# Layer 1's attention: one mask addition and one row of maxima per even step instead of two halves each

## The chip, the cores and the metric

One core of one Trainium2 chip. The metric is the device time of one execution in microseconds (us): the median over several runs. Engines are named as the profile names them: PE is TensorE (PEld its weight loads), DVE is VectorE, ACT is ScalarE, POOL is GpSimd, SP is SyncE, which issues most transfers.

## The reference

Eight sequences of 128 tokens and 512 features pass through two layers, each a gated cross attention and a gated feed-forward part. Layer 0's attention has 32 heads of 128 over 256 keys; its feed-forward part is a routed one with a shared path. Layer 1's attention is what the change touches: the rows are normalised, 32 query heads of 16 features in 8 groups of keys and values look at the 128 context rows of the same sequence:

```python
scores = jnp.einsum('bghnd,bgsd->bghns', query, key) / D_HEAD ** 0.5
scores = jnp.where(mask, scores, jnp.finfo(scores.dtype).min)
attention = jax.nn.softmax(scores, axis=-1)
out = jnp.einsum('bghns,bgsd->bghnd', attention, value)
...
return out @ w_out.T
```

The product with w_out is scaled by a gate and added to the rows. Layer 1's feed-forward part then picks one of eight experts for each token from a gate's logits and multiplies the token with that expert's matrix. All of it is float32; nearly every large product is made of three passes over a high and a low part of its operands.

## The kernel before

The stage of layer 1's attention runs from about 861 to 980 us. It has 16 steps k = 0 to 15 (QUADS1 = 16), two for each of the 8 sequences: b = k // 2, and k % 2 picks 16 of the 32 heads. A step's scores are 16 heads x 128 keys = 2048 columns on 128 partitions (the tokens). PE writes them into banks 0 to 3 of PSUM (`scores`, L1880). VectorE reads them in two halves of 1024 columns (two banks, 8 heads): `mask_add(k, half)` (L1466) adds the mask, one row of 128 repeated for each head, and writes to the tile `work`, which has room for two steps (k % 2); `maxima1(k, half)` (L1473) takes the maximum of each head into `max1`. GpSimd subtracts it in place (`shift1`, L795), ScalarE takes the exponential in place (`exp1`, L1067), both half by half. One step later PE transposes the exponentials (`probs_T`, L1895, into banks 4 and 5), ScalarE copies them to SBUF (`probs_copy`, L1063), and PE multiplies them with the values (`values`, L1908, into bank 6; a column of ones in the values gives the row sums). ScalarE copies bank 6 to `rows1(k)`, which is the last of the four 512-column pieces of the same step's scores in `work` (L1110 in one step, else L1123), PE transposes it back (`rows_back`, L1916), and VectorE divides by the sums (`rows`, L1480 and L1483).

Beside this, with b behind by two sequences, come the output rows of a finished sequence: transposed on PE (`rows_T`, L1929), rounded by ScalarE (`rowsT_high`, L1071), the low part subtracted on VectorE (`rowsT_low`, L1490), the product with w_out on PE (`rows_out`, L441 to L443), the residual and the normalisation's sums on VectorE (`residual1`, L1495, L1180 to L1182), then the rows transposed for the gate (`rows_of_X`, L1942; `normT_copy`, L1076), the gate's logits (`gate1`, L1955) and the choice of an expert (`choose`, L1418 to L1423). Expert matrices are loaded, converted on ScalarE (L1045) and split on GpSimd (L770) in the same steps.

There is no scheduler: each engine works through an order written out by hand, and semaphores link them. VectorE's loop over k (L1500 to L1534) has, in an even step: `choose` parts 1 and 2, `rowsT_low`, mask half 0, mask half 1, maxima half 0, `rows(k-2)`, maxima half 1, `residual1`. In an odd step: mask half 0, maxima half 0, `rows(k-2)`, mask half 1, `choose` part 0, maxima half 1. Step 0 has the odd step's order. PE's loop (L1959 to L1989) has, in an even step: scores(k), probs_T(k-1, 0), rows_back(k-2), rows_out, probs_T(k-1, 1), values(k-1). In an odd step: scores(k), rows_back(k-2), probs_T(k-1, 0), rows_of_X, probs_T(k-1, 1), gate1, values(k-1), rows_T for the next. ScalarE's loop (L1087 to L1129) has conversions, probs_copy(k-1, 0 and 1), exp1(k, 0), rowsT_high in odd steps, the copy of rows1(k-1), exp1(k, 1). GpSimd's has shift1(k, 0), shift1(k, 1), then small normalisation work and a split.

The waits that matter here, from step 2 on: `mask_add(k, 0)` waits for the scores of step k and for the transposes of step k-2, half 0 (p1_T); `mask_add(k, 1)` for those of half 1 and besides for `rows_back(k-2)` (o1_back), as `rows1(k-2)` lies in the piece of `work` that it overwrites. `maxima1` waits for its addition and for GpSimd's subtraction of step k-2. PE's scores of step k+1 wait for both additions of step k, `values(k-1)` waits for `rows(k-2)` (o1_row).

Of the kernel before, what the change touches and what calls it, by code (L numbers as in the profile page):

```python
# [13 lines left out]
ALU = mybir.AluOpType  # L14
# [6 lines left out]
AX_X = mybir.AxisListType.X  # L21
AX_XY = mybir.AxisListType.XY

P = 128
# [19 lines left out]
QUADS1 = 2 * B  # L44
# [17 lines left out]
def program(nc, x, ctxT, mask, g_xattn, g_ffn, Wq, Wk, Wv, Wo, gate0, up_w, down_w, fc1_w, fc2_w,  # L62
            latent_w, ln_gamma, ln_beta, wqT, wkT, wvT, woutT, gate1T, gate1_b, expertT, expert_b, out):
    ctx = ExitStack()
    with ctx:
        def sb(name, shape, dt=F32):
            return ctx.enter_context(nc.sbuf_tensor(name, shape, dt))

        def sem(name):
            return ctx.enter_context(nc.semaphore(name))  # L70

        PS = ctx.enter_context(nc.psum_tensor("PS", [P, 8, 512], F32))
# [8 lines left out]
        work = sb("work", [P, 8, 512])  # L81
# [26 lines left out]
        max1 = sb("max1", [P, 2, 16])  # L108
# [20 lines left out]
        def region(at, words):  # L129
            return arena[:, at:at + words] if at < END else arena_end[:, at - END:at - END + words]  # L130
# [33 lines left out]
        maskr = region(RD + 2048, P)  # L164
# [132 lines left out]
        s1_mm = sem("s1_mm")  # L297
        s1_add = sem("s1_add")
        s1_max = sem("s1_max")
        s1_sub = sem("s1_sub")  # L300
        s1_exp = sem("s1_exp")
        p1_T = sem("p1_T")
# [3 lines left out]
        o1_back = sem("o1_back")  # L306
# [129 lines left out]
        def f32(ap):  # L436
            return ap.bitcast(F32)
# [39 lines left out]
        def scores1(k, half):  # L477
            return work[:, k % 2 * 4 + 2 * half:k % 2 * 4 + 2 * half + 2, :]

        def heads1(ap):  # L480
            return ap.rearrange("p a (h t) -> p (a h) t", h=4)
# [7 lines left out]
        def tasks1(k):  # L489
            first = (k - 4) // 2 if k % 2 == 0 and 4 <= k <= QUADS1 else None  # L490
            second = (k - 5) // 2 if k % 2 == 1 and 5 <= k <= QUADS1 + 1 else None
            third = (k - 6) // 2 if k % 2 == 0 and 6 <= k <= QUADS1 + 2 else None
            return first, second, third
# [34 lines left out]
        def _(sp):  # L528
# [10 lines left out]
            def load_late(c):  # L539
                src, _, _, dst = mlp_chunk(c)  # L540
                load_raw(c, src, dst)
# [620 lines left out]
        def _(dve):  # L1162
# [232 lines left out]
            def q1_low(n):  # L1395
                half, m = n // M1, n % M1
                hi, lo = hilo(qT1[:, half], m)
                dve.wait_ge(q1_hi, n + 1)
                dve.scalar_tensor_tensor(out=lo, in0=q1_bank(n), scalar=SCALE1, in1=f32(hi),
                                         op0=ALU.mult, op1=ALU.subtract).then_inc(q1_lo, 1)  # L1400
# [8 lines left out]
            def choose(b, part):  # L1409


                if part == 0:
                    dve.wait_ge(g1_mm, b + 1)
                else:
                    dve.wait_ge(g1_part, CHOICE * b + part)
                if part == 0:
                    dve.wait_ge(ln_rstd, 3 * B + b + 1)
                    done = dve.scalar_tensor_tensor(out=logit1[:, :], in0=task_bank(b)[:, 0:NE], scalar=rb[:, b, 0:1],  # L1418
                                                    in1=gb1[:, :], op0=ALU.mult, op1=ALU.add)
                elif part == 1:  # L1420
                    done = dve.max(top1[:, :], logit1[:, :])
                else:
                    done = dve.max_index(idx1[:, b, :], top1[:, :], logit1[:, :])  # L1423
                done.then_inc(g1_part, 1)
# [35 lines left out]
            def mask_add(k, half):  # L1460
                dve.wait_ge(s1_mm, k + 1)
                if k >= 2:
                    dve.wait_ge(p1_T, 4 * (k - 2) + 2 * half + 2)
                    if half:
                        dve.wait_ge(o1_back, k - 1)
                dve.tensor_tensor(heads1(scores1(k, half)), heads1(PS[:, 2 * half:2 * half + 2, :]),  # L1466
                                  f32(maskr).unsqueeze(1).broadcast_to([P, 8, P]), ALU.add).then_inc(s1_add, 1)

            def maxima1(k, half):
                dve.wait_ge(s1_add, 2 * k + half + 1)  # L1470
                if k >= 2:
                    dve.wait_ge(s1_sub, 2 * (k - 2) + half + 1)
                dve.tensor_reduce(max1[:, k % 2, 8 * half:8 * half + 8], heads1(scores1(k, half)), AX_X, ALU.max).then_inc(s1_max, 1)  # L1473

            def rows(k):
                b, pair = k // 2, k % 2
                dve.wait_ge(o1_back, k + 1)
                if k >= 1:
                    dve.wait_ge(o1_row, k)
                link(dve.reciprocal(rsum1[:, :].unsqueeze(2), out1()[:, :, D1:D1 + 1]))  # L1480
                if pair == 0 and b >= 2:
                    dve.wait_ge(g1_mm, b - 1)
                dve.tensor_tensor(hrow[:, b % 2, :].rearrange("p (g h d) -> p h g d", g=G1, h=SLOTS1)[:, 2 * pair:2 * pair + 2],  # L1483
                                  out1()[:, :, 0:D1].rearrange("p (h g) d -> p h g d", h=2),
                                  rsum1[:, :].rearrange("p (h g) -> p h g", h=2).unsqueeze(3).broadcast_to([P, 2, G1, D1]), ALU.mult
                                  ).then_inc(o1_row, 1)

            def rowsT_low(b):
                dve.wait_ge(o1_hi, b + 1)
                dve.tensor_tensor(OT1[:, b % 2, 1], task_bank(b).rearrange("p (k t) -> p k t", k=KT), f32(OT1[:, b % 2, 0]),  # L1490
                                  ALU.subtract).then_inc(o1_lo, 1)

            def residual1(b):
                dve.wait_ge(y1_mm, b + 1)
                dve.scalar_tensor_tensor(out=X[:, b, :], in0=task_bank(b), scalar=gate[:, 1:2], in1=X[:, b, :],  # L1495
                                         op0=ALU.mult, op1=ALU.add).then_inc(y1_acc, 1)
                dve.wait_ge(y1_acc, b + 1)
                ln_stats(3 * B + b)

            for k in range(QUADS1 + 2):  # L1500
                first, second, third = tasks1(k)
                if third is not None and third < B - 2:
                    choose(third, 1)
                    choose(third, 2)
                if first is not None:
                    rowsT_low(first)
                if k == 0:
                    dve.wait_ge(gs_mm, 1)
                    dve.scalar_tensor_tensor(out=gw1[:, :, :], in0=bank[7][:, 0:NE].unsqueeze(1).broadcast_to([P, KT, NE]),
                                             scalar=-1.0 / D, in1=gw1[:, :, :], op0=ALU.mult, op1=ALU.add  # L1510
                                             ).then_inc(gs_made, 1)
                    q1_low(M1)
                if k == 1:
                    q1_low(M1 + 2)
                if k < QUADS1:
                    mask_add(k, 0)
                if k % 2 == 0 and k >= 2 and k < QUADS1:
                    mask_add(k, 1)
                if k < QUADS1:
                    maxima1(k, 0)  # L1520
                if 2 <= k < QUADS1 + 2:
                    rows(k - 2)
                if k < QUADS1 and (k % 2 or k == 0):
                    mask_add(k, 1)
                if second is not None and second < B - 2:
                    choose(second, 0)
                if k < QUADS1:
                    maxima1(k, 1)
                if k == 0:
                    q1_low(M1 + 1)  # L1530
                if k == 2:
                    q1_low(M1 + 3)
                if first is not None:
                    residual1(first)  # L1534
# [562 lines left out]
```

## Time and profile before

| | |
|---|---|
| median of 3 runs | 1065.84 us (1064.54 to 1067.28) |
| the profiled execution | 1065.7 us, of which span 1064.0 us |
| granted clock of TensorE, mean | 0.991 |
| PE busy | 1028.2 us, 97% of the span |
| VectorE busy | 602.9 us, 57% |
| ScalarE busy | 509.8 us, 48% |
| GpSimd busy | 415.2 us, 39% |

The times are of one profiled execution; its start is 0 us. A busy PE is a PE with an unfinished record: matmuls are pipelined and their ends are modelled. The mean shares are over all stages; layer 1's attention is about a tenth of the span, and its shares differ from these. The idle time ahead of an instruction is given in square brackets, with what ended it.

### The profile page before, as it was taken

To read this page: it belongs to the slowest core of one execution; us is meant where nothing else is said; L and a number is where in the kernel's file an instruction comes from. 1 tells how busy PE (TensorE), PEld (TensorE's weight loads), DVE (VectorE), ACT (ScalarE), POOL (GpSimd) and SP (SyncE) were. 2 spreads that over 40 slices of the span, in tenths; PEclk is the share of its full clock that TensorE was granted. 3 is DMA by queue.
4 is the path that set the end of the run, shared out by engine and by line. 5 is a ranking of instruction groups with operands and counts; after the bars stand their busy time and mean duration, and the time that the engine had idled before them with its cause. 6 is when DMAs were issued, how large, how long until landed. Compare 5 with 4: busy or idle time off the path is not lost.

```text
span 1064.0 us, 15775 instructions
## 1 busy us (share of the span) xinstructions
PE 1028.2 (97%) x5869; PEld 857.1 (81%) x5869; DVE 602.9 (57%) x1046; ACT 509.8 (48%) x1179; POOL 415.2 (39%) x334
## 2 busy tenths in 40 slices
PE   7999989999999999999999999999999998998897
PEld 5888878888888888888888888877787876776686
DVE  6712345545554555554555455774565868997743
ACT  4321255544554555554455454653323367887342
POOL 1500343333333333333333332443610658777353
PEclk9999989999999999999999999999999999999899
DMA  8836622222222222222222222322100212222420
GB/s 293 246 107 191 193 90 90 90 89 90 88 77 79 85 89 90 89 89 91 89 86 78 79 86 90 110 69 79 51 1 1 70 54 58 61 60 61 122 97 22
DMA packets 80699, 97.87 MB, mean 92 GB/s; under 512 B 8671, under 2 KB 43231, under 8 KB 80625
## 3 DMA queue, kind: packets, MB, share of 16 engines
q1 hardware_dynamic: 78224, 92.66, 28.0%
q0 software_dynamic: 2400, 4.21, 1.3%
q8 instruction: 48, 0.79, 0.3%
q14 instruction: 27, 0.21, 0.1%
HBM read 77.70 MB, written 22.81 MB: 94 GB/s over the span
## 4 chain that ended last, share of the span: by engine, by line
PE 84%; DVE 7%; ACT 3%; issue 2%; POOL 2%; DMA 2%; SPq 1%; POOLq 0%; DVEq 0%; ACTq 0%
PE PS L441 23%; PE PS L443 23%; PE PS L442 23%; PE PS L1720 5%; PE PS L2054 4%; PE PS L1895 1%; POOL work L795 1%; DVE max L1473 1%; PE PS L1908 1%; ACT work L1067 1%; DMA Kscr<-arena 1%; PE PS L1615 1%; PE PS L2031 1%; DVE work L1466 1%; PE PS L1916 1%
## 5 line engine op out<-in xcount | busy, mean ns | idle before, releaser
L441 PE MATMUL PS<-arena 128*128 128x512 f32 (+1 forms) x1016 | 375.7, 370 | 15.2 <-DVE arena L1174 6.9
L443 PE MATMUL PS<-arena 128*128 128x512 f32 (+1 forms) x1016 | 370.8, 365 | 0.0
L442 PE MATMUL PS<-arena 128*128 128x512 f32 (+1 forms) x1000 | 365.0, 365 | 0.0
L733 POOL TENSOR_TENSOR work<-work,rinv 128x1024 f32<-128x1024 f32 x64 | 121.2, 1894 | 340.1 <-DVE rinv L1276 340.1
L441 PEld LDWEIGHTS PS<-arena 128*128 128x128 f32 x1016 | 193.5, 190 | 50.2 <-issue 9.6
L443 PEld LDWEIGHTS PS<-arena 128*128 128x128 f32 x1016 | 193.1, 190 | 31.0
L442 PEld LDWEIGHTS PS<-arena 128*128 128x128 f32 x1000 | 190.6, 191 | 27.9
L943 ACT ACTIVATE work<-PS,nmax 128x256 f32<-128x256 f32 x256 | 119.1, 471 | 68.2 <-DVE nmax L1260 68.2
L1260 DVE TENSOR_REDUCE nmax<-PS 128x2 f32<-128x512 f32 x128 | 87.6, 686 | 78.6 <-PE PS L443 78.6
L936 ACT CAST arena_end<-PS 128x512 fp32r<-128x512 f32 x64 | 37.5, 586 | 179.7 <-PE PS L443 179.7
L441 PE MATMUL PS<-arena,arena_end 128*128 128x512 f32 x264 | 109.4, 414 | 2.2 <-DVE arena_end L1269 1.5
L443 PE MATMUL PS<-arena,arena_end 128*128 128x512 f32 x264 | 103.3, 391 | 0.0
L442 PE MATMUL PS<-arena,arena_end 128*128 128x512 f32 x264 | 103.0, 390 | 0.0
L1291 DVE SCALAR_TENSOR_TENSOR XW<-PS,gate,XW 128x512 f32<-128x512 f32 x64 | 48.0, 750 | 67.2 <-PE PS L443 67.2
L738 POOL TENSOR_TENSOR arena<-raw,arena 128x512 fp32r<-128x512 f32 x56 | 72.4, 1293 | 30.0 <-ACT arena L969 30.0
L1285 DVE TENSOR_TENSOR arena<-PS,arena 128x512 fp32r<-128x512 f32 x128 | 81.8, 681 | 1.2 <-ACT arena L958 1.2
L1280 DVE SCALAR_TENSOR_TENSOR arena<-PS,arena 128x512 fp32r<-128x512 f32 x60 | 41.5, 691 | 56.2 <-ACT arena L950 56.2
L795 POOL TENSOR_TENSOR work<-work,max 128x1024 f32<-128x1024 f32 x32 | 60.4, 1898 | 29.0 <-DVE max L1473 28.4
L958 ACT CAST arena<-PS 128x512 fp32r<-128x512 f32 x128 | 68.6, 594 | 0.3 <-PE PS L1720 0.3
L1720 PE MATMUL PS<-ident,work 128*128 128x128 f32 x512 | 66.3, 272 | 0.0
L1720 PEld LDWEIGHTS PS<-ident,work 128*128 128x128 f32 x512 | 59.6, 140 | 7.7
L443 PEld LDWEIGHTS PS<-arena,arena_end 128*128 128x128 f32 x264 | 49.6, 188 | 11.4
(178 smaller groups left out, 1326.5 us busy)
## 6 DMA issues: line engine op xcount, KB each, us to landing
arena<-Kscr SPq DMA_DIRECT2D x64, 256.0 KB, 3.0
arena<-Vscr SPq DMA_DIRECT2D x64, 256.0 KB, 2.6
raw<-in_Wq SPq DMA_DIRECT2D x32, 256.0 KB, 3.6
Kscr<-arena SPq DMA_DIRECT2D x32, 256.0 KB, 2.8
Vscr<-arena SPq DMA_DIRECT2D x32, 256.0 KB, 2.9
raw<-in_Wo SPq DMA_DIRECT2D x32, 256.0 KB, 3.6
raw<-in_expertT SPq DMA_DIRECT2D x32, 256.0 KB, 2.8
XR<-XW SPq DMA_DIRECT2D x8, 257.0 KB, 4.0
```

Source lines behind the costliest of these rows:

```text
L441: pe.matmul(acc, w[0], m[0], start=first, stop=False)
L442: pe.matmul(acc, w[0], m[1], start=False, stop=False)
L443: return pe.matmul(acc, w[1], m[0], start=False, stop=last)
L733: pool.tensor_tensor(pr, pr, rinv[:, c % 2, :].unsqueeze(2).broadcast_to([P, QUAD, KEYS]), ALU.mult).then_inc(p_norm, 1)
L738: pool.tensor_tensor(lo, raw[:, (C_STEP + c) % 4, :], f32(hi), ALU.subtract).then_inc(chunk_split, 1)
L795: pool.tensor_tensor(sc, sc, max1[:, k % 2, 8 * half:8 * half + 8].unsqueeze(2).broadcast_to([P, 8, P]), ALU.subtract).then_inc(s1_sub, 1)
L943: e = act.activation(prob[:, c % 2, h * KEYS:(h + 1) * KEYS], bank[h // 2][:, (h % 2) * KEYS:(h % 2 + 1) * KEYS], ACT.Exp, bias=nmax[:, c ...
L958: act.copy(PT[:, 0, k, :], bank[2 + k]).then_inc(pt_hi, 1)
L1260: dve.tensor_reduce(nmax[:, c % 2, 2 * k:2 * k + 2], bank[k].rearrange("p (h t) -> p h t", h=2), AX_X, ALU.max, negate=True).then_inc(s_ma ...
L1285: dve.tensor_tensor(PT[:, 1, k, :], bank[2 + k], f32(PT[:, 0, k, :]), ALU.subtract).then_inc(pt_lo, 1)
L1291: dve.scalar_tensor_tensor(out=X[:, b, :], in0=bank[5], scalar=gate[:, 0:1], in1=X[:, b, :], op0=ALU.mult, op1=ALU.add).then_inc(y_acc, 1)
L1720: mm = pe.transpose(bank[2 + k][:, h * P:(h + 1) * P], prob[:, (c - 1) % 2, h * KEYS + k * P:h * KEYS + (k + 1) * P], ident[:, :])
```

## The change

In the even steps from 2 to 14, two new functions take the place of the halves. `mask_step(k)` adds the mask to all 2048 columns in one operation and `maxima_step(k)` takes all 16 maxima in one. Each raises its semaphore by two, so that no other engine's wait changes. `mask_step` has the waits of both halves ahead of it, `maxima_step` waits for the whole addition. `rows(k-2)`, which stood between the two maxima, follows both. Odd steps and step 0 keep their halves and their order. No other engine's program is touched.

```diff
+            def mask_step(k):
+                dve.wait_ge(s1_mm, k + 1)
+                if k >= 2:
+                    dve.wait_ge(p1_T, 4 * (k - 2) + 4)
+                    dve.wait_ge(o1_back, k - 1)
+                at = k % 2 * 4
+                dve.tensor_tensor(heads1(work[:, at:at + 4, :]), heads1(PS[:, 0:4, :]),
+                                  f32(maskr).unsqueeze(1).broadcast_to([P, 16, P]), ALU.add).then_inc(s1_add, 2)
+
+            def maxima_step(k):
+                dve.wait_ge(s1_add, 2 * k + 2)
+                if k >= 2:
+                    dve.wait_ge(s1_sub, 2 * (k - 2) + 2)
+                at = k % 2 * 4
+                dve.tensor_reduce(max1[:, k % 2, 0:16], heads1(work[:, at:at + 4, :]), AX_X, ALU.max).then_inc(s1_max, 2)
...
-                if k < QUADS1:
+                if k % 2 == 0 and 2 <= k < QUADS1:
+                    mask_step(k)
+                    maxima_step(k)
+                elif k < QUADS1:
                     mask_add(k, 0)
-                if k % 2 == 0 and k >= 2 and k < QUADS1:
-                    mask_add(k, 1)
-                if k < QUADS1:
                     maxima1(k, 0)
                 if 2 <= k < QUADS1 + 2:
                     rows(k - 2)
...
-                if k < QUADS1:
+                if k < QUADS1 and (k % 2 or k == 0):
                     maxima1(k, 1)
```

## Rows read from the trace of the kernel before

**Rows 1.** One period: us; busy PE, PEld, DVE, ACT, POOL; clock; DMA.

```profile
916.53:930.47 13.94, 13.62 (x160) 10.63 (x152) 13.26 (x22) 11.28 (x19) 10.81 (x9) 1.00 0.20 58
```

**Rows 2.** The chain that ended last, one period: start us, us, what.

```profile
918.38 0.06 DVE work L1466
...
919.53 1.22 DVE max L1473
...
920.81 1.91 POOL work L795
...
923.80 0.48 ACT work L1123
...
925.86 0.44 PE PS L1942 x4
...
929.85 0.59 ACT arena L1071
```

**Rows 3.** Timeline of VectorE: start us, us, engine, line, operation.

```profile
876.23 1.22 DVE L1466 TENSOR_TENSOR work<-PS,arena 128x1024 f32<-128x1024 f32 x1 [0.43 <-PE PS L1916]
...
916.53 0.69 DVE L1490 TENSOR_TENSOR arena<-PS,arena 128x512 fp32r<-128x512 f32 x1 [0.41 <-ACT arena L1071]
917.14 2.47 DVE L1466 TENSOR_TENSOR work<-PS,arena 128x1024 f32<-128x1024 f32 x2
...
924.22 1.22 DVE L1466 TENSOR_TENSOR work<-PS,arena 128x1024 f32<-128x1024 f32 x1
925.48 1.22 DVE L1473 TENSOR_REDUCE max<-work 128x8 f32<-128x1024 f32 x1
...
927.24 1.22 DVE L1466 TENSOR_TENSOR work<-PS,arena 128x1024 f32<-128x1024 f32 x1
928.37 0.22 DVE L1418 SCALAR_TENSOR_TENSOR logit<-PS,XW,gb 128x8 f32<-128x8 f32 x1
```

**Rows 4.** Timeline around the second addition, steps 4 and 8.

```profile
889.79 0.60 PE L1916 MATMUL PS<-ident,work 128*128 128x128 f32 x4
890.53 1.23 DVE L1466 TENSOR_TENSOR work<-PS,arena 128x1024 f32<-128x1024 f32 x1 [0.82 <-PE PS L1916]
...
916.92 0.59 ACT L1123 COPY work<-PS 128x512 f32<-128x512 f32 x1
...
917.65 0.60 PE L1916 MATMUL PS<-ident,work 128*128 128x128 f32 x4
```

**Rows 5.** Groups of VectorE's instructions, shapes apart: busy us, mean ns.

```profile
L1260 DVE TENSOR_REDUCE nmax<-PS 128x2 f32<-128x512 f32 x128 | 87.6, 686 | 78.6 <-PE PS L443 78.6
...
L1466 DVE TENSOR_TENSOR work<-PS,arena 128x1024 f32<-128x1024 f32 x32 | 39.0, 1219 | 3.6 <-PE PS L1880 2.2 <-PE PS L1916 1.3
L1473 DVE TENSOR_REDUCE max<-work 128x8 f32<-128x1024 f32 x32 | 38.8, 1213 | 0.4
...
L1490 DVE TENSOR_TENSOR arena<-PS,arena 128x512 fp32r<-128x512 f32 x8 | 5.5, 691 | 4.8 <-ACT arena L1071 4.8
...
L1577 DVE TENSOR_SCALAR arena<-late 128x1920 fp32r<-128x1920 f32 x1 | 2.2, 2205 | 0.0
```

**Rows 6.** Timeline of GpSimd, VectorE, PE and ScalarE within that period.

```profile
920.81 3.76 POOL L795 TENSOR_TENSOR work<-work,max 128x1024 f32<-128x1024 f32 x2 [1.81 <-DVE max L1473]
920.93 0.43 DVE L1483 TENSOR_TENSOR hrow<-PS,rsum 128x256 f32<-128x256 f32 x1
...
923.19 0.98 PE L1880 MATMUL PS<-arena 32*128 32x256 f32 x24
...
928.71 1.06 ACT L1067 ACTIVATE work<-work 128x1024 f32<-128x1024 f32 x1 [0.63 <-POOL work L795]
```

**Rows 7.** Busy time by stretch: PE first, the clock third last.

```profile
875.00:889.00 14.00, 9.73 (x122) 6.62 (x121) 11.95 (x15) 11.68 (x20) 12.44 (x9) 1.00 0.27 77
980.00:990.00 10.00, 7.71 (x45) 6.25 (x45) 7.39 (x22) 3.33 (x7) 6.38 (x17) 1.00 0.35 79
990.00:1000.00 10.00, 7.63 (x33) 5.96 (x33) 7.93 (x33) 3.52 (x6) 0.00 (x0) 0.66 0.39 137
```

## The prediction

> **What bounds the kernel now.** I read the busy time of one stretch first. In the stage that the change touches, two steps, an even one and an odd one, take 13.94 us and then repeat; in such a period PE has a record running 13.62 us (98%) and VectorE 13.26 (95%) [rows 1]. Both look full, so a busy share cannot say which wait ends last, and the next view is the chain over this period.
>
> The chain [rows 2] closes on itself. The transposed rows are rounded on ScalarE (L1071, ending just ahead of 916.53 here and at 930.44 one period later), VectorE subtracts (L1490), adds the mask for both halves (L1466), takes the maxima of half 0 (L1473, 919.53), GpSimd subtracts them (L795, 920.81), ScalarE takes the exponential (L1067) and copies the rows (L1123, until 923.80 + 0.48 = 924.28), PE works from there on, and ScalarE rounds again at 929.85. It has no slack: each piece starts within 0.1 us of the end of the one before. So a delay between L1490 and L795 of an even step moves everything behind it by the same amount.
>
> The reader should see one more thing in the chain: the second addition is entered at 918.38, not at 918.27. Back to back, two unrelated operations on VectorE start 1.13 us apart at 1024 columns (927.24 to 928.37), which from 917.14 would be 918.27 [rows 3]. The 0.11 us more is its wait for the transposes of L1916: they run from 917.65 for 0.60 us, to 918.25 [rows 4], and 0.13 us later the addition starts. In step 4 the same wait is plain: L1916 ends at 890.39, the second addition starts at 890.53 with 0.82 us idle ahead of it [rows 4]. So today half 0 is added under the cover of that wait, and half 1 starts the moment it ends.
>
> **The change part by part.** It touches the seven even steps k = 2 to 14. Two additions of 1024 columns and two maxima of 1024 become one each of 2048; both waits (the transposes of L1895 and of L1916 that free the score buffers) stand ahead of the one addition; and `rows(k-2)` comes after all the maxima, not between them.
>
> *Duration of an operation of 2048.* No row has one. With the addition 1.219 us at 1024 columns and its PSUM neighbour L1490 0.691 us at 512, 512 columns cost 0.528, so 2048 cost 1.219 + 1.056 = 2.27. For the maxima 1.213 and 0.686 give 2.27 too [rows 5]. Bounds: with no fixed part at all 4 x 0.528 = 2.11; with nothing saved 2 x 1.219 = 2.44; the nearest row in size, 2.205 us for 1920 columns (L1577), scales to 2.35. I take 2.27, as two sizes of the same kinds of operation give it.
>
> *The start.* The merged addition cannot start before L1916 has ended, so it starts where the second half starts now, 918.38, not at 917.14. These 1.24 us cost nothing by themselves, as the first maxima are already queued behind the second addition; but the addition of half 0 loses its cover.
>
> *From there to GpSimd.* Addition 918.38 to 920.65. The maxima need its end: dependent operations start 1.26 us apart at 1.22 us each (924.22 to 925.48 [rows 3]), a gap of 0.04. Maxima 920.69 to 922.96. GpSimd starts 0.07 after the maxima's end (919.53 + 1.21 against 920.81), so at 923.03. Now it is 920.81. **Each even step is 2.22 us later:** 1.16 because the maxima start 2.31 after the addition and not 1.15, and 1.06 because half 0 waits for the maxima of half 1.
>
> *What else moves, and whether it hides.* GpSimd's second subtraction is issued right behind the first (two in 3.76 us, in one row), so it moves by 2.22 and no more [rows 6]. `rows(k-2)` ended at 921.36 [rows 6]; it now starts 2.27 - 0.08 after 920.69 and ends near 923.6. Behind it wait PE's products with V (L1908), about 1 us of work, and behind them the scores of the odd step (L1880, now 923.19, 0.98 us): products 923.7 to 924.7, scores to 925.7, so the odd step's first addition moves from 924.22 to about 925.8, by 1.6. That is less than 2.22, so it stays beside the chain: its exponential, now 928.71 for 1.06, ends at 929.77 + 1.6 = 931.4 [rows 6], ahead of L1071, due at 929.85 + 2.2 = 932.1. The rows copy on ScalarE (L1123) waits for the products, 924.7, and is queued behind the exponential, which ends at 923.80 + 2.22 = 926.0; hidden. The residual follows `rows(k-2)` and three short operations on VectorE with it, all ahead of the odd step's addition, so done by 925.8; PE transposes its result at 925.86 + 2.2 [rows 2]; hidden. If these covers were gone, `rows(k-2)`, whose end moves by 923.6 - 921.36 = 2.2 us, would replace the 2.22 and not add to it. No DMA is issued, moved or given a new wait; SP's loads follow the conversions, which are in the same queues, so each buffer comes free later by as much as its next content is needed later.
>
> *Does it come back next period?* No: L1916 follows the same end of the transposed rows on PE and ScalarE as L1490 does (L1123 starts 0.39 after L1490, 916.92 [rows 4] against 916.53), so the place of the wait in the period stays. Step 2 begins its second addition in the same way, at 876.23 after 0.43 us idle behind L1916, as does step 4 [rows 3, 4], so I count the same 2.22 for each. So 7 x 2.22 = 15.5 us. After step 14 the chain goes on over L1123 and PE, with nothing that would absorb it.
>
> The sum is made against the profiled execution's 1065.7 us (span 1064.0 and 1.7 around it), 0.14 below the median of 1065.84: 1065.7 + 15.5 = 1081.2. With the bounds of the durations, twice -0.16 to +0.17 in each of seven steps, 1079.0 to 1083.6.
>
> The Trainium skill (VectorE: DVE Perf Modes, The TRN2 errata) gives (N + 151) / 0.96 ns for a float32 tensor_tensor; by that 2048 columns are an estimate of 2.29 us and the sum is 0.1 us larger for that term in all.
>
> **The rivals.**
>
> *A. The forecast,* both delays on the ring, 0.79.
>
> *B. The wait does not bind,* 0.08: the buffers are free at 917.14 after all, and the merged addition starts there. Then GpSimd starts at 917.14 + 2.27 + 0.04 + 2.27 + 0.07 = 921.79, 0.98 later than now, and 7 x 0.98 = 6.9 gives 1072.6. Against it stands the idle time named for L1916 in steps 2 and 4, and the 0.11 us in every later one; for it, that the ends of PE's records are modelled.
>
> *C. Not slower,* 0.05. VectorE is busy 13.26 of 13.94 us [rows 1], and the one idle time that its timeline shows in the period is 0.41 us for L1071 [rows 3]. If the engine's own queue sets the period, not the chain, what counts is its work: an unrelated operation costs 1.13 us at 1024 columns and 0.61 at 512 (916.53 to 917.14 [rows 3]), so 0.09 of each is fixed; two fewer save 0.18, the new dependence costs 0.13, net 0.05; by full durations it is at most 4 x 1.216 - 2 x 2.27 = 0.32 a step. Seven steps give 0.4 to 2.3 us, 1063.4 to 1065.3. It decides only if GpSimd's start of half 0 has 2.2 us to spare; the chain gives it none. The Trainium skill's rule for chained operations (VectorE: DVE Perf Modes, Rules for kernel authors) is "Minimize op *count*, not sems"; by that rule the time would be C's.
>
> *D. The clock falls as well,* 0.08. The granted clock is 1.00 in the stage, and is 0.66 in 990 to 1000, where the level was 1.2 and not 2.4 GHz for two thirds of the time, behind ten microseconds in which PE was busy 77%. Against it: 875 to 889 was at 1.00 with PE busy 69% [rows 7]; the new period has about 13.6 of 16.2 us, 84%. The price is PE's part of the ring, 5.5 us (924.3 to 929.85 [rows 2]): one period at 1.2 GHz adds 5.5, all seven 38; 1087 to 1120.
>
> **How the numbers follow.** The time is that of A, 1081.2. B lies below, D above; the clock's low stretches after the stage can fall elsewhere by chance and move A by some 2 us. From B's 1072 to 1086, 13% are left out. A difference under 0.3%, 3.2 us, cannot be told from none. A, B and D are all slower by more: 0.95. C ends within 0.3%: 0.04, and 0.01 for a gain beyond.
>
> **What would show it.** Right: L1466 seven times at 2048 columns, 2.2 to 2.35 us each, starting 0.13 after L1916 with about 1.2 us idle on VectorE ahead of it; GpSimd's L795 in even steps 2.2 us later behind L1071 than now; the period 16.2 us; PE and VectorE with idle time they did not have; the stage 15.5 longer and everything before and after as long as now. Wrong: a merged addition that starts right behind L1490 (B), a period of 13.9 (C), or a granted clock below 1.00 before 985 us (D). Two durations that sum to over 4.9 or under 4.2 us would mean that the size is off and not the mechanism.

## The result, and the profile after

| | before | changed |
|---|---|---|
| median | 1065.19 us (4 runs) | 1089.70 us (1089.34 to 1091.58, 4 runs) |
| profiled execution, span | 1064.0 us | 1088.2 us |
| granted clock, mean | 0.991 | 0.979 |

The change makes the kernel slower: ratio 1.0225, 95% interval 1.0211 to 1.0239, some 24 us. The forecast was 1081.2 us with a range of 1072 to 1086, so the sign is right and the size is not. The new lines move the later ones by 16: L1916 is now L1932, L1895 L1911, L1490 L1506, the halves' maxima L1489; the merged addition is L1475, the merged maxima L1483.

The groups of VectorE in the stage, changed kernel, shapes apart (count, busy us, mean ns, idle time ahead of them), as in [rows 5]:

```profile
L1475 DVE TENSOR_TENSOR work<-PS,arena 128x2048 f32<-128x2048 f32 x7 | 16.0, 2292 | 11.1 <-PE PS L1932 11.1
L1483 DVE TENSOR_REDUCE max<-work 128x16 f32<-128x2048 f32 x7 | 16.0, 2286 | 0.6
```

Seven additions and seven maxima of 2048 columns take 2.29 us each, and VectorE now sits idle 11.1 us ahead of the additions (3.35 us in step 2, 1.95 in step 4, 1.16 or 1.17 in each of the other five), for the transposes that bring the rows back. The timeline of VectorE in two periods of the changed kernel, as in [rows 3]:

```profile
908.08 0.69 DVE L1506 TENSOR_TENSOR arena<-PS,arena 128x512 fp32r<-128x512 f32 x1 [0.50 <-ACT arena L1071]
909.93 2.29 DVE L1475 TENSOR_TENSOR work<-PS,arena 128x2048 f32<-128x2048 f32 x1 [1.17 <-PE PS L1932]
912.32 2.29 DVE L1483 TENSOR_REDUCE max<-work 128x16 f32<-128x2048 f32 x1
...
926.17 2.29 DVE L1475 TENSOR_TENSOR work<-PS,arena 128x2048 f32<-128x2048 f32 x1 [1.16 <-PE PS L1932]
928.55 2.29 DVE L1483 TENSOR_REDUCE max<-work 128x16 f32<-128x2048 f32 x1
...
943.22 2.29 DVE L1475 TENSOR_TENSOR work<-PS,arena 128x2048 f32<-128x2048 f32 x1 [1.17 <-PE PS L1932]
```

The addition stands 1.85 us behind the start of L1506, where the second half stood before (918.38 against 916.53), and the maxima 2.38 behind the addition. The reader should then compare the periods: 909.93 to 926.17 is 16.24 us, 926.17 to 943.22 is 17.05. Nothing on VectorE differs between them. The difference stands in the windows of the same kernel (us; PE, PEld, DVE, ACT, POOL busy; granted clock; DMA):

```profile
909.93:926.17 16.24, 13.47 (x150) 10.81 (x149) 13.38 (x19) 11.28 (x19) 10.75 (x9) 1.00 0.19 50
926.17:943.22 17.05, 14.71 (x150) 12.06 (x149) 13.38 (x20) 11.30 (x19) 10.76 (x9) 0.90 0.17 47
992.50:1088.20 95.70, 84.17 (x396) 67.27 (x393) 46.67 (x96) 33.48 (x53) 41.95 (x53) 0.88 0.25 75
```

PE does the same 150 matmuls with 1.24 us more on record, at a granted clock of 0.90: for part of the period it runs at 1.2 and not 2.4 GHz. Which part, the chain of the changed kernel shows, one period later (start us, us, what):

```profile
943.22 2.30 DVE work L1475
...
945.60 2.30 DVE max L1483
...
947.96 1.91 POOL work L795
...
951.48 1.11 PE PS L1932 x4
952.60 1.33 PE PS L1911 x8
953.93 0.44 PE PS L1958 x4
```

The four transposes of L1932 take 1.11 us on the chain, against 0.66 in the same place of a period at full clock (918.19), and the eight of L1911 take 1.33 us, against 0.87. Ahead of them PE had been idle, in the timeline of the same kernel; the first line is from a period at full clock, the other three from one with a low stretch:

```profile
915.37 1.07 PE L1924 MATMUL PS<-late,V1w 128*32 128x256 f32 x16 [1.93 <-DVE hrow L1499]
...
945.66 1.03 PE L1911 MATMUL PS<-ident,work 128*128 128x128 f32 x8
948.66 1.07 PE L1924 MATMUL PS<-late,V1w 128*32 128x256 f32 x16 [1.96 <-DVE hrow L1499]
949.66 1.39 PE L1896 MATMUL PS<-arena 32*128 32x256 f32 x24
```

The products with V wait for the division of the rows (L1499), which now stands behind all the maxima. PE is idle for 1.96 us there, in a period that had no such gap before, and the scores behind it (L1896) take 1.39 us instead of 0.98 [rows 6]. A second gap lies ahead of L1932, 0.84 us at full clock and 0.43 here; in all PE is idle 2.8 us of a period of 16.24. The gap alone does not settle whether the clock falls: the period from 909.93 has it too, 1.93 us long, and stays at 1.00, as does the one before it (from 893.68).

**The account of the profiled execution.** Up to the first addition of the stage the changed kernel is 0.38 us later (861.72 against 861.34). From there to the last period's L1506 (992.50; before, L1490 at 972.25) it loses 19.9 us: 7 x 2.32 = 16.2 at full clock, and 3.7 in the periods with a low stretch, 0.8 in each of the last four and 0.5 between steps 2 and 4. The rest of the kernel, whose code is the same, takes 95.70 us at a clock of 0.88; before it took this (window of the kernel before):

```profile
972.25:1064.00 91.75, 79.58 (x398) 63.47 (x395) 45.64 (x96) 33.47 (x53) 42.21 (x53) 0.93 0.27 79
```

That is 3.95 us more. 0.4 + 16.2 + 3.7 + 3.95 = 24.2, the difference of the spans.

### The profile page after: what moved, and what is told of

Its sections match the earlier page's. It is cut to its first block, busy times and chain, and to the rows that moved or that the text cites. A ratio compares the mean times of both kernels' runs of the same rounds, so it can differ in the third digit from the quotient of the medians.

```text
span 1088.2 us, 15754 instructions
## 1 busy us (share of the span) xinstructions
PE 1038.2 (95%) x5869; PEld 868.2 (80%) x5869; DVE 604.9 (56%) x1032; ACT 510.2 (47%) x1179; POOL 414.7 (38%) x334
## 4 chain that ended last, share of the span: by engine, by line
PE 84%; DVE 8%; ACT 2%; DMA 2%; POOL 1%; issue 1%; SPq 0%; POOLq 0%; DVEq 0%; ACTq 0%
PE PS L441 23%; PE PS L442 22%; PE PS L443 22%; PE PS L1736 5%; PE PS L2070 4%; PE PS L1911 2%; DVE work L1475 1%; DVE max L1483 1%; POOL work L795 1%; PE PS L1932 1%; PE PS L1924 1%; PE PS L1896 1%; PE PS L2010 1%; ACT work L1067 1%; DMA Kscr<-arena 1%
## 5 line engine op out<-in xcount | busy, mean ns | idle before, releaser
L795 POOL TENSOR_TENSOR work<-work,max 128x1024 f32<-128x1024 f32 x32 | 60.4, 1897 | 49.1 <-DVE max L1483 29.0
```

The source lines that it names most:

```text
L795: pool.tensor_tensor(sc, sc, max1[:, k % 2, 8 * half:8 * half + 8].unsqueeze(2).broadcast_to([P, 8, P]), ALU.subtract).then_inc(s1_sub, 1)
```

## The experiments

The theory after the result: each even step loses 2.3 us on the ring through VectorE, in two like parts (the addition's length behind the wait, the maxima's length), and the PE idle time that this opens brings the granted clock down, which costs the rest. The rivals: one of the parts alone carries the loss; the wait is not what the merged addition starts behind; the low stretches of the clock have nothing to do with the idle time. Ratios are against the kernel before, run on the same chip.

### Only the additions merged

```diff
 if k % 2 == 0 and 2 <= k < QUADS1:
     mask_step(k)
-    maxima_step(k)
 elif k < QUADS1:
     mask_add(k, 0)
+if k < QUADS1:
     maxima1(k, 0)
...
-if k < QUADS1 and (k % 2 or k == 0):
+if k < QUADS1:
     maxima1(k, 1)
```

> Even steps 2 to 14 add the mask in one operation of 2048 columns (with both waits ahead of it), but take the maxima in two halves with rows(k-2) between them, as before. Theory (the ring through VectorE, each length counts): the addition starts behind L1916 at the same place as the second half does now, the first maxima start 2.38 us after it (the gap read in the changed kernel) and not 1.15, so GpSimd starts 1.23 us later in each of seven steps: 8.6 us, 1073.8 us against 1065.2, plus 0.8 us for each period in which TensorE's granted clock falls, if it falls. A rival, in which the merged maxima alone make the loss because rows(k-2) stands behind them, gives no more than 1 us over the kernel before. A second rival, in which the additions of other costs are hidden, gives 1065.

Measured: 1.0101 (95% interval 1.0066 to 1.0137), 1077.0 against 1066.4 us. The timeline of this kernel, one even step:

```profile
937.44 2.29 DVE L1475 TENSOR_TENSOR work<-PS,arena 128x2048 f32<-128x2048 f32 x1 [1.16 <-PE PS L1932]
939.77 1.22 DVE L1489 TENSOR_REDUCE max<-work 128x8 f32<-128x1024 f32 x1
...
941.07 1.90 POOL L795 TENSOR_TENSOR work<-work,max 128x1024 f32<-128x1024 f32 x1 [3.01 <-DVE max L1489]
```

The maxima start 2.33 us behind the addition (expected 2.38), GpSimd 3.63, where it was 2.43 before; the period is 15.12 us (922.32 to 937.44), 1.19 over the 13.93 of before. Seven of them are 8.3 us; the ratio's interval spans 7.0 to 14.6 us over before. One stretch of low clock stands in the stage (0.82 between 881 and 889 us); from step 4 on the clock is 1.00.

### Only the maxima merged

```diff
 if k % 2 == 0 and 2 <= k < QUADS1:
-    mask_step(k)
+    mask_add(k, 0)
+    mask_add(k, 1)
     maxima_step(k)
```

> Even steps add the mask in two halves as before, but take all sixteen maxima in one operation of 2048 columns, ahead of rows(k-2). Theory: the second addition starts where it does now, the maxima 1.26 us after it (dependent), and last 2.29, so GpSimd starts 1.26 + 2.29 + 0.07 = 3.62 us after the second addition's start, now 2.43: 1.19 us later in each of seven steps, 8.3 us, about 1073.5, plus clock losses if PE's idle time brings them. Together with the kernel that merges only the additions it should make up the change: 1.23 + 1.19 = 2.42 against 2.32 read per step. The rival that only the lost cover of the first addition counts gives 1065 here.

Measured: 1.0099 (1.0068 to 1.0129), 1076.2 against 1066.4 us. Its timeline:

```profile
934.85 2.46 DVE L1466 TENSOR_TENSOR work<-PS,arena 128x1024 f32<-128x1024 f32 x2
937.40 2.29 DVE L1483 TENSOR_REDUCE max<-work 128x16 f32<-128x2048 f32 x1
...
939.77 1.90 POOL L795 TENSOR_TENSOR work<-work,max 128x1024 f32<-128x1024 f32 x1 [3.16 <-DVE max L1483]
```

The period is 15.18 us (922.22 to 937.40), 1.25 over before. Both parts count, nearly alike, so neither rival in which one of them alone makes the loss stands. 1.19 + 1.25 = 2.44 is 0.13 more than the 2.31 of the changed kernel: maxima that depend on the operation right before them start after its end (here 0.09 us after 934.85 + 2.46), more than 0.1 us later than unrelated ones would, and each of these two kernels pays for that once, as does the changed kernel for both parts together. Here too the clock fell once, between 877 and 888 us (0.69), and is 1.00 from step 4 on.

### The merged addition without the wait

ScalarE copies the rows to a space of their own, so that nothing in the scores' buffer is waited for. They are stored rounded (float32r); this part of the computation is changed.

```diff
+def rounded_rows(k):
+    return region(RD + 2304 + k % 2 * 512, 512)
+
 def rows1(k):
-    return work[:, k % 2 * 4 + 3, :]
+    return f32(rounded_rows(k))
...
-act.copy(rows1(k - 1), bank[6])
+act.copy(rounded_rows(k - 1), bank[6])
...
 # mask_step
-dve.wait_ge(o1_back, k - 1)
```

> The changed kernel, but ScalarE copies the rows before rows_back into a space of their own (two of 512 columns, stored rounded as float32r, so that part of the computation is changed), and mask_step no longer waits for rows_back. Theory: the merged addition starts right behind L1490, 0.61 us after its start, and not 1.85; GpSimd's start of half 0 is then 0.61 + 2.38 + 2.29 + 0.07 = 5.35 us after L1490's start against 4.28 in the kernel before and 6.6 in the changed one: 1.07 us later than before in five steps, about 0.7 in step 2 and 0.3 in step 4, so 6.3 us over before, 1071.5, at full clock; period 15.0 us. Rival (the wait is not what the merged addition starts behind): like the changed kernel, 1089.7.

Measured: 1.0078 (1.0055 to 1.0101), 1074.8 against 1066.4 us. Its timeline (three lines more ahead of these functions):

```profile
931.47 0.69 DVE L1508 TENSOR_TENSOR arena<-PS,arena 128x512 fp32r<-128x512 f32 x1 [0.50 <-ACT arena L1074]
932.08 2.28 DVE L1477 TENSOR_TENSOR work<-PS,arena 128x2048 f32<-128x2048 f32 x1
934.45 2.29 DVE L1485 TENSOR_REDUCE max<-work 128x16 f32<-128x2048 f32 x1
...
936.81 1.90 POOL L798 TENSOR_TENSOR work<-work,max 128x1024 f32<-128x1024 f32 x1 [2.97 <-DVE max L1485]
```

The addition starts 0.61 us behind L1508 and not 1.85, GpSimd 5.34 behind it, forecast 5.35. The period is 15.00 us; the changed kernel has 16.24 at full clock. So its merged addition does start behind the transposes of the rows, and that wait is worth 1.24 us a period there. The median, 8.4 us over before, is 2.1 more than the 6.3 forecast at full clock; the clock was 0.82 once in the stage, between 877 and 886 us.

### The same wait taken from the halves

```diff
 # mask_add
-if half:
-    dve.wait_ge(o1_back, k - 1)
```

with the rows in a space of their own as above, in the kernel before.

> The kernel before with its halves kept, but with the rows copied to a space of their own (rounded as float32r, so that part of the computation is changed) and no wait of mask_add for rows_back. Theory: the second addition starts 1.13 us after the first and not 1.24, 0.11 us less in the five steps from 6 on, up to 0.5 and 0.9 us in steps 2 and 4: at most 2 us, about 1065. It shows that the wait costs the kernel before nearly nothing, whereas the changed kernel loses 1.26 us a period by it (16.25 against 14.99).

Measured: 0.9998 (0.9987 to 1.0009), 1066.1 us in both. In its trace the two additions take 2.35 us together, where they took 2.47 [rows 3], and the period is 13.80 us (915.99 to 929.79), 0.13 less. With halves the wait is worth that much a period, and nothing that the median shows, as the first addition runs under it.

### PE kept busy in the gap

```diff
 # PE, ahead of values(k - 1, 0)
+if k % 2 == 0 and 2 <= k < QUADS1:
+    pe.wait_ge(s1_add, 2 * k + 2)
+    for _ in range(7):
+        pe.matmul(bank[0], identr, KD[:, 0, 0, 0:512], start=True, stop=True)
```

> The changed kernel with seven extra PE products of 128x128 by 128x512 into bank 0 in each even step, after the merged addition has read it and ahead of values(k-1), where PE sits idle for 1.96 us (their results are overwritten by the next scores). Theory (the lost clock is brought about by the idle gaps of PE that the change opens in each period): the granted clock stays at 1.00 in the stage, all periods take 16.25 us and not 17.04, and the stage is 3.7 us shorter: about 1086, or 1082 if the longer low stretches behind the stage go as well. Rival (the low stretches come from something else, as time since the start): the same dips, period 17.04, 1089.7; if the extra products are themselves on the chain, longer than 1089.7.

Measured: 1.0157 (1.0128 to 1.0186), 1083.6 against 1066.4 us. I ran it again beside the changed kernel on one chip, first the changed kernel, then the one with the extra products:

> The changed kernel once more, beside the next one on the same chip: 1089 to 1090, periods of 17.04 us from the third on, with low stretches of the clock in the stage.

> The changed kernel with seven extra PE products in the idle time of each even step, once more, beside the one without them. Theory (the clock loss is brought about by the idle time): 6 to 7 us faster than the changed kernel, 3.7 of it in the stage and the rest behind it; no low stretch between 890 and 990 us. Rival (the first time was chance): both alike.

Measured: 1.0224 (1.0204 to 1.0243), 1089.9 us, for the changed kernel, and 1.0166 (1.0141 to 1.0191), 1084.4 us, with the products: 5.5 us between the medians. The changed kernel's low stretches begin one period earlier in this profile than in the first one, in the period from step 6 on, which ran at 1.00 there:

```profile
909.13:926.21 17.08, 14.62 (x150) 12.00 (x149) 13.37 (x19) 11.33 (x19) 10.75 (x9) 0.90 0.15 47
```

So the same gap (1.93 us in both) came with a low stretch in one execution and without one in another. Windows of the second run with the products, a period and the rest of the kernel:

```profile
924.27:940.52 16.25, 15.10 (x157) 12.02 (x156) 13.38 (x19) 11.29 (x19) 10.77 (x9) 1.00 0.16 49
987.42:1083.10 95.68, 84.34 (x396) 67.69 (x394) 46.36 (x96) 33.51 (x53) 42.02 (x53) 0.88 0.25 75
```

157 matmuls and not 150, and a period of 16.25 at a clock of 1.00: more work on PE, and the period is 0.8 us shorter. All periods from step 4 on are 16.25 in both profiles with the products. The seven products leave 0.30 us of the gap. The second line is a miss of the expectation: the part behind the stage is as long as in the changed kernel (95.68 against 95.70), at the same 0.88. In the first run it was 93.35 us at 0.93:

```profile
988.65:1082.00 93.35, 80.13 (x396) 64.53 (x394) 45.66 (x96) 33.47 (x53) 42.12 (x53) 0.93 0.25 77
```

So the low clock in the stage, from step 4 on, needs the idle time of PE that the change opens: it goes when that is filled. The one behind the stage does not go with it.

### How much of the gap

```diff
-    for _ in range(7):
+    for _ in range(3):
```

> The changed kernel with three extra PE products in the idle time of each even step, where seven kept the clock up: they fill 0.7 of the 1.96 us. Either the low stretches stay, with periods of 17.04 us, or they go, with 16.25; the theory that idle time brings them does not say which, and the run shows how much of it has to be filled.

Measured in a single run: 1085.0 us (before 1067.4). A window of this kernel, one period:

```profile
940.69:956.93 16.24, 14.17 (x153) 11.26 (x152) 13.38 (x19) 11.27 (x19) 10.76 (x9) 1.00 0.16 50
```

Three products, 0.70 us of PE's record more than in the changed kernel, were enough to keep the clock at 1.00 in every period of the stage; the gap ahead of L1924 is still 1.23 us. The length of a gap does not sort the cases either: in step 2 this kernel has one of 2.13 us (ahead of 880.76) and stays at 1.00, and the merged addition without the wait has one of 1.55 us there (ahead of 877.43) and falls to 0.82. What decides is open.

### The division of the rows ahead of the maxima

```diff
     mask_step(k)
+    rows(k - 2)
     maxima_step(k)
...
-if 2 <= k < QUADS1 + 2:
+if 2 <= k < QUADS1 + 2 and (k % 2 or k == QUADS1):
     rows(k - 2)
```

> The changed kernel, but in the even steps rows(k-2) stands between the merged addition and the merged maxima, so that PE's products with V need not wait for the maxima. At full clock the maxima start 0.44 us later than in the changed kernel (two short operations of 0.28 and 0.34 us, less the 0.18 that the unrelated start saves), so the period is 16.7 us and not 16.25. PE's idle time is then in one piece of about 3 us behind the odd step's scores, as the products go ahead. Theory (any idle time of this size brings the clock down): low stretches again, period 17.1 us or more. Rival (the place of the idle time counts): clock 1.00 in the stage and a period of 16.7.

Measured in a single run: 1098.8 us (before 1067.4), the slowest of all. Its timeline and a window:

```profile
949.11 2.29 DVE L1475 TENSOR_TENSOR work<-PS,arena 128x2048 f32<-128x2048 f32 x1 [1.16 <-PE PS L1933]
951.94 2.27 DVE L1483 TENSOR_REDUCE max<-work 128x16 f32<-128x2048 f32 x1
...
957.80 0.81 PE L1933 MATMUL PS<-ident,work 128*128 128x128 f32 x4 [2.91 <-ACT work L1123]
```

```profile
949.11:967.20 18.09, 15.02 (x150) 12.29 (x149) 13.30 (x20) 11.57 (x19) 10.75 (x9) 0.91 0.15 45
```

The maxima start 2.83 us behind the addition, 0.45 more than in the changed kernel, as expected; the idle time of PE has moved to one piece of 2.9 us ahead of L1933; and the period is 18.09 us. The expectation had 16.7 at full clock, and in another period of the same length (909.80 to 927.89, clock 0.91) the three groups of transposes behind the gap take 0.91, 1.71 and 0.85 us on the chain, where a period of the changed kernel at full clock has 0.66, 0.87 and 0.44: 1.5 us more, which is about the difference. One period, from 927.89, took 19.36 us at 0.82. So idle time in one piece brings low stretches as well, and the lost cover of PE is not bought back by moving the gap.

### The halves in another order

The other way round: in the kernel before, the maxima of half 0 go under the wait.

```diff
 if k < QUADS1:
     mask_add(k, 0)
+    maxima1(k, 0)
 if k % 2 == 0 and k >= 2 and k < QUADS1:
     mask_add(k, 1)
-if k < QUADS1:
-    maxima1(k, 0)
```

> The kernel before with its halves kept, but in even steps the maxima of half 0 go ahead of the addition of half 1 (the order that the odd steps have), so that they run under the wait for rows_back. Theory: the maxima start 1.26 us after the first addition, 918.40 and not 919.53 in the period shown, GpSimd 1.13 us earlier. But ScalarE's exponential of half 0 stands in its queue behind the two copies of the step before, which end at 922.56, and now starts at 922.74: so only 0.18 us of the 1.13 reach the chain, 1.2 us in seven steps, 1065 against 1066: within the noise. Rival (the chain through VectorE is alone): 1.13 x 7 = 7.9 us faster, 1058.

Measured: 1.0007 (0.9996 to 1.0018). Its timeline in one even step:

```profile
917.07 1.22 DVE L1473 TENSOR_REDUCE max<-work 128x8 f32<-128x1024 f32 x1
918.37 1.90 POOL L795 TENSOR_TENSOR work<-work,max 128x1024 f32<-128x1024 f32 x1 [0.58 <-DVE max L1473]
920.17 1.07 ACT L1063 COPY late<-PS 128x512 f32<-128x512 f32 x2 [1.06 <-PE PS L1894]
921.13 1.07 ACT L1067 ACTIVATE work<-work 128x1024 f32<-128x1024 f32 x1
```

GpSimd ends at 920.27, and ScalarE's exponential starts at 921.13, right behind the copies in its own queue. The period is 13.83 us (915.83 to 929.66), 0.10 less than before and not 1.13: close behind the ring through VectorE lies one through PE and ScalarE, whose copies wait for PE's transposes (1.06 us, L1894). No kernel of this study is faster than the one before.

## Why the prediction missed, point by point

**What bounds the kernel.** Held. The ring through L1490, the addition, the first maxima, GpSimd and PE has no slack: the way from L1506 to L795 of an even step grew by 2.32 us (924.32 to 930.92), and the period by 2.31.

**The start of the merged addition.** Held: behind the transposes in all seven steps, with 1.17 us idle from step 6 on (forecast about 1.2), and the run without the wait gives the 15.0 us that the same sum gives for it.

**The duration and the delay of a step.** Small miss. 2.29 us and not 2.27 for both operations, and the merged maxima start 0.09 and not 0.04 us behind the addition's end; 2.32 and not 2.22 a step, 16.2 and not 15.5 us. The prediction's estimate by the formula of the Trainium skill (VectorE: DVE Perf Modes, The TRN2 errata) is 2.29 us for the addition, and the trace agrees (2.292). That the rule of the same page of the Trainium skill (Rules for kernel authors), "Minimize op *count*, not sems", decides (rival C) the trace does not bear out here: two operations fewer per even step, and each removed one alone costs 1.2 us, as what counts is the place of the first half's result and not the engine's time.

**What stays hidden.** Held where VectorE and ScalarE are concerned: the odd step's addition does wait 0.39 us for the scores (L1896), and that stays off the chain at full clock. But the step also had PE's products with V start near 923.7, behind the moved rows, and called that hidden. They do start 2.0 us later against the second addition (5.44 us behind it at 915.37, where they had been 3.44 behind it at 921.82). They delay nothing on the chain, but PE stands idle while they wait, and that idle time is what the lost clock in the stage hangs on.

**The clock: the step that failed.** In rival D the prediction saw that PE would be busy some 84% of a new period (13.47 of 16.24, 83%), held against it that 875 to 889 had been at full clock with 69% [rows 7], and put the loss at zero with a chance of 0.08 for anything else. A busy share over a long stretch did not tell: periods at 83% had low stretches, and two of them, in the same trace, had none. What the runs show in place of a loss of zero is 0.8 us a period in which the clock fell, in four periods of one execution and five of another, 3.7 us of the stage in the first (0.5 of it between steps 2 and 4). It takes the idle time that the change opens: where the merged addition had no wait, where only one of the two operations was merged, or where three or seven products stood in the gap, there was no low stretch from step 4 on. Idle time is needed for it and not sufficient; what decides between a period that falls and one that does not stays open. The price was off too: 5.5 us a period, for the whole PE part of the ring at 1.2 GHz, where 0.8 was measured, as only a part of each period ran low. In the medians the products that fill the gap are worth 5.5 us.

**Nothing behind the stage changes.** Missed: 3.95 us more in the profiled execution, at a clock of 0.88 against 0.93, where the prediction allowed some 2 us by chance. Without it the profiled execution would have taken 1086.0 us, the edge of the range, so both losses of clock made the miss. This one is open. It does not need the low stretches in the stage, as a run without them had it too (95.68 us), and another with the same code had 93.35; the order of halves swapped, which changes nothing there either, has 93.25 at 0.91. The same code behind the stage took between 91.75 and 95.70 us in these profiles, longer where the clock was lower. What places the low stretches there was not tried.

In sum: 24.5 us between the medians, of which 16.2 are the two lengths and 5.5 what the extra products win back; some 3 are left, and the profiles put them behind the stage.

## What to carry to other kernels

Before two halves are merged, ask what the first half runs under and who takes its result: here the first addition ran under a wait and the first maxima fed GpSimd while the second were still to be taken, and a merged operation gives up both, though it saves instructions and VectorE has no more to do. Where TensorE is the busy engine, new idle time of some 2 to 3 us in a repeating period has to be counted twice, as time and as a possible fall of the clock; the price is that of the matmuls that stand behind the gap. A delay on a ring without slack comes out in full, whereas a gain on it stops at the next ring, which here lies 0.1 us behind.

## What was not expected of the hardware

More work on PE made the kernel faster: seven products a period into a bank whose content is overwritten, 1.6 us of PE's time, took 5.5 us off the median (1089.9 to 1084.4), and in a single run three products did nearly the same (1085.0). And one and the same gap of 1.93 us came with a low stretch in some periods and without one in others. The merged maxima start 0.08 to 0.09 us behind the end of the addition that they depend on, be it one of 2048 columns (926.17 + 2.29 to 928.55) or of 1024, where maxima of 1024 columns start 0.04 us behind either; why was not tried.
